# Gram products as three split products of 120 columns each, with a low part of every projected block

## The chip, the cores and the metric

The kernel runs on the 8 NeuronCores of one Trainium2 chip, each core with its own 16 of the 128 graphs and its own copy of the weights. The metric is the device time of the slowest core in microseconds. Engines: PE is TensorE, PEld its weight loads, DVE VectorE, ACT ScalarE, POOL GpSimd, SP SyncE with the DMA queue.

## The reference

For each of 128 graphs of 120 nodes with 512 features, x + layer 1 of the normalised x, and then x + layer 2 of the normalised result. Layer 1 works in the eigenvectors of the graph Laplacian and has an attention over maximum-pooled columns. Layer 2 is the one that the change touches:

```python
z_l = jnp.einsum('bnd,ed->bne', h, W_lang)
z_g = jnp.einsum('bnd,ed->bne', h, W_grav)
v = jnp.einsum('bnd,ed->bne', h, W_V)
zn = z_l / jnp.maximum(jnp.linalg.norm(z_l, axis=-1, keepdims=True), EPS)
A_l = jnp.maximum(jnp.einsum('bnd,bmd->bnm', zn, zn), 0.0) * not_eye
sq = jnp.sum(z_g * z_g, axis=-1, keepdims=True)
d2 = jnp.maximum(sq + jnp.swapaxes(sq, -1, -2) - 2.0 * jnp.einsum('bnd,bmd->bnm', z_g, z_g), 0.0)
A_g = jnp.exp(-d2 / (2.0 * sigma * sigma)) * not_eye
K = w_l * K_l + (1.0 - w_l) * K_g
out = jnp.einsum('bnm,bmd->bnd', K, v)
return jnp.einsum('bnd,ed->bne', out, W_O)
```

K_l and K_g are A_l and A_g, masked and divided by their row sums. The two products of z with itself are the Gram products.

## The kernel before, in words

The first part of the program, some 570 us, finds the eigenvectors on every core and prepares the weights. The second part takes the 16 graphs of a core in four groups of four (`QUAD`). For each group the schedule has 16 slots (`SLOTS`); in a slot the engines do, in a fixed order that every engine walks through by itself, first the stages of layer 1 of the running graphs (`layer1`), and then the parts of layer 2 of the group before (`layer2`), so that layer 1 of one group runs beside layer 2 of another. The second part is therefore six bodies long, and layer 2's Gram products occur in four of them; the last of these has no layer 1 beside it.

Layer 2 is cut into pieces: `T0` to `T3` transpose h, `L0` to `L3` project it on W_lang in four blocks of 128 outputs, `G0` to `G3` on W_grav, `GL` and `GG` are the Gram products, `RL` and `RG` spread a diagonal over the rows by a product with ones, `V0` to `V3` are v, `KT` and `O0` to `O3` the last products. Pieces L, G and V, GL and GG have four parts each. The table `PART_SLOT` puts the parts into slots. The pieces take three banks of PSUM in turn (`rot`, the piece's place in `PIECES` modulo 3): PE waits until a bank is free, raises `full`, and who has read the bank raises `free`.

h is held as two rounded parts, `ht_hi` and `ht_lo` (type F32R, PE's rounded f32), as are the weights; `three` (L1423) then makes a product of hi·hi, lo·hi and hi·lo, one record each in the profile. The low part of h is made on DVE by `low_part` (L1707), after ACT has made the high one (L1529). The projected blocks come out with 480 columns, four graphs of 120. ACT copies each (L1541) to `z_t`, an f32 tile, and frees the bank. L and G blocks share `z_t`: `G0` is copied only when `GL` is full.

A Gram part is one graph: four products of one 128x120 block of `z_t` with itself, added up in the bank (L1454). They are in true f32, of which one product is two records, each with its weight load. `GL` waits before its first part until all blocks of `L` are taken, `GG` the same for `G`. ACT copies the finished Gram, DVE takes the diagonal (L1658 of `GL`, L1666 of `GG`), and later multiplies with the spread one (L1680).

Within a slot DVE does layer 1's stages first, then for the pieces that are complete in that slot the low part of a T piece or the residual of an O piece, and then the vector steps of layer 2. The piece `L0` is complete in slot 7, `L1` to `L3` in slot 8, `G0` and `GL` in slot 10, `G1` to `G3` and `RL` in slot 12, `GG` in slot 14.

Of the kernel before, what the change touches and what calls it, by code (L numbers as in the profile page):

```python
# [6 lines left out]
F32, F32R, BF16 = mybir.dt.float32, mybir.dt.float32r, mybir.dt.bfloat16  # L7
ACT = mybir.ActivationFunctionType
# [7 lines left out]
B, N, D = 128 // CORES, 120, 512  # L16
HID = 128
P = 128
# [812 lines left out]
QUAD = 4  # L831
QUADS = B // QUAD
DC = D // P
# [3 lines left out]
QN = QUAD * N  # L837
# [67 lines left out]
def vector_steps(slot):  # L905
    return [v for v in VECTOR_SLOT if VECTOR_SLOT[v] == slot]
# [62 lines left out]
def build(nc, x, adj, w, out):  # L969
    with ExitStack() as ctx:  # L970
        def sb(name, shape, dt=F32, c=ctx):
            return c.enter_context(nc.sbuf_tensor(name, shape, dt))

        def sem(name):
            return ctx.enter_context(nc.semaphore(name))
# [7 lines left out]
        ident, ones = keep.ident, keep.ones  # L983
# [15 lines left out]
        with ExitStack() as solver:  # L999
# [263 lines left out]
        rs2, sh2 = [sb(f"rs2_{i}", [N, QUAD]) for i in range(2)], [sb(f"sh2_{i}", [N, QUAD]) for i in range(2)]  # L1263
        h2 = sb("h2", [N, 2, D])
        ht = [sb("ht_hi", [P, DC, QUAD, N], F32R), sb("ht_lo", [P, DC, QUAD, N], F32R)]
        zz = sb("z_t", [P, DC, QUAD, N])
        vv = sb("v", [N, QUAD, D])
        gl, gg = sb("gram_l", [N, QUAD, N]), sb("gram_g", [N, QUAD, N])
        ta, tc = sb("work_a", [N, QUAD, N]), sb("work_c", [N, QUAD, N])
# [4 lines left out]
            "max0", "max1", "exp0", "exp1", "rsum", "scaled", "pt0", "pt1", "ptc0", "ptc1", "wy", "z", "uz", "x1",  # L1274
            "stats", "aggr", "eps", "rstd", "shift")}
        M = {n: sem("b_" + n) for n in (
            "h", "sq_l", "diag_l", "diag_g", "dist", "exp", "mix", "pow", "chain", "ones", "high")}
        s_xin = [[sem(f"s_xin{k}_{i}") for i in range(QUAD)] for k in range(2)]
        s_store = [sem(f"s_store{i}") for i in range(QUAD)]
        full, free = [sem(f"b_full{i}") for i in range(BANKS)], [sem(f"b_free{i}") for i in range(BANKS)]  # L1280
        bank = Bank(full, free)
        CHAIN = 13

        with ExitStack() as own:
# [3 lines left out]
            rot = pb[5:8]  # L1288
# [66 lines left out]
            def _(pe):  # L1355
# [67 lines left out]
                def three(bk, x_t, w_t, start, stop):  # L1423

                    for n, (a, b) in enumerate(((0, 0), (1, 0), (0, 1))):
                        last = nc.tensor.matmul(bk, x_t[a], w_t[b], start=(start and n == 0), stop=(stop and n == 2))  # L1426
                    return last

                def layer2(p, part, t):

                    q = t - 2 if p in LATE else t - 1
                    bk = rot[bank.of(p)]
                    if part == 0:
                        bank.wait_free(pe, p, t)
                    k = int(p[1]) if p[1].isdigit() else 0
                    if p[0] == "T":
                        pe.wait_ge(M["h"], q * QUAD + (k + 1))
                        for c in range(DC):
                            last = nc.tensor.transpose(bk[:, c * N:(c + 1) * N], h2[:, k % 2, c * P:(c + 1) * P],
                                                       ident[0:N, 0:N])  # L1440
                    elif p in ("L0", "L1", "L2", "L3", "G0", "G1", "G2", "G3"):
                        if p == "L0" and part == 0:
                            for tp in ("T2", "T3"):
                                bank.wait_taken(pe, tp, t)
                        w_t = wl_t if p[0] == "L" else wg_t
                        last = three(bk[:, 0:QN],
                                     [w_t[0][:, part, k * P:(k + 1) * P], w_t[1][:, part, k * P:(k + 1) * P]],
                                     [h[:, part, :, :].rearrange("p a n -> p (a n)") for h in ht], part == 0, part == DC - 1)
                    elif p in ("GL", "GG"):
                        if part == 0:  # L1450
                            for e in range(1, DC):
                                bank.wait_taken(pe, f"{p[1]}{e}", t)
                        for e in range(DC):
                            last = nc.tensor.matmul(bk[0:N, part * N:(part + 1) * N], zz[:, e, part, :], zz[:, e, part, :],  # L1454
                                                    start=(e == 0), stop=(e == DC - 1))
                    elif p[0] == "V":
                        if part == 0 and bank.of(p) != bank.of(f"T{k}"):
                            bank.wait_taken(pe, f"T{k}", t - 1 if p in LATE else t)
                        last = three(bk[0:N, :], [h[:, part, k, :] for h in ht],
                                     [wvo[0][:, part, :], wvo[1][:, part, :]], part == 0, part == DC - 1)  # L1460
                    elif p in ("RL", "RG"):
                        pe.wait_ge(M["diag_l" if p == "RL" else "diag_g"], q + 1)
                        src = ta if p == "RL" else tc
                        last = nc.tensor.matmul(bk[0:N, 0:QN], ones[0:N, 0:N], src[:, :, :].rearrange("p a n -> p (a n)"),
                                                start=True, stop=True)
                    elif p == "KT":
                        if t == QUADS + 1:

                            pe.wait_ge(M["exp"], q + 1)
                            warm_products(nc, keep.idle, bA, WARM_LAST)  # L1470
                        pe.wait_ge(M["mix"], q + 1)
                        for i in range(QUAD):
                            last = nc.tensor.transpose(bk[0:N, i * N:(i + 1) * N], ta[:, i, :], ident[0:N, 0:N])
                    else:
                        if k == 0:
                            bank.wait_taken(pe, "KT", t)
                        bank.wait_taken(pe, f"V{k}", t if k == 3 else t - 1)
                        last = nc.tensor.matmul(bk[0:N, :], kt[:, k, :], vv[:, k, :], start=True, stop=True)  # L1478
                    if part == PARTS[p] - 1:
                        last.then_inc(full[bank.of(p)], 1)  # L1480
# [11 lines left out]
            def _(act):  # L1492
                A = nc.scalar.activation
# [23 lines left out]
                def layer2(p, t):  # L1517

                    bk = rot[bank.of(p)]
                    k = int(p[1]) if p[1].isdigit() else 0  # L1520
                    if p[0] in "O" or p in ("RL", "RG"):
                        return
                    bank.wait_full(act, p, t)
                    if p == "G0":
                        bank.wait_full(act, "GL", t)
                    quad = bk[0:N, 0:QN].rearrange("p (a n) -> p a n", a=QUAD)
                    wide = bk[:, 0:QN].rearrange("p (a n) -> p a n", a=QUAD)
                    if p[0] == "T":
                        A(ht[0][:, :, k, :], wide, ACT.Copy).then_inc(M["high"], 1)  # L1529
                        return  # L1530
                    elif p in ("L0", "L1", "L2", "L3", "G0", "G1", "G2", "G3"):
                        dst, src = zz[:, k, :, :], wide
                    elif p == "GL":
                        dst, src = gl[:, :, :], quad
                    elif p == "GG":
                        dst, src = gg[:, :, :], quad
                    elif p[0] == "V":
                        dst, src = vv[:, k, :], bk[0:N, :]
                    elif p == "KT":
                        dst, src = kt[:, :, :], quad  # L1540
                    A(dst, src, ACT.Copy).then_inc(free[bank.of(p)], 1)  # L1541
# [28 lines left out]
            def _(dve):  # L1570
                V = nc.vector
# [135 lines left out]
                def low_part(p, t):  # L1707
# [3 lines left out]
                    V.tensor_tensor(ht[1][:, :, k, :], rot[bank.of(p)][:, 0:QN].rearrange("p (a n) -> p a n", a=QUAD),  # L1711
                                    ht[0][:, :, k, :], ALU.subtract).then_inc(free[bank.of(p)], 1)

                def residual(p, t, par):

                    k = int(p[1])
                    bank.wait_full(dve, p, t)
                    V.tensor_tensor(x1[par][:, k, :], rot[bank.of(p)][0:N, :], x1[par][:, k, :], ALU.add)\
                        .then_inc(free[bank.of(p)], 1)

                def body(t, par, first, second, third):
                    for slot in range(SLOTS):
                        for i, s in stages(slot, first, second):
                            layer1(t, par, i, s)
                        for p in complete_in(slot, second, third):
                            if p[0] == "T":
                                low_part(p, t)
                            elif p[0] == "O":
                                residual(p, t, par)
                        if third and slot < len(LATE_STEPS):  # L1730
                            layer2(LATE_STEPS[slot], t - 1)
                        if second:
                            for step in vector_steps(slot):
                                layer2(step, t)
# [38 lines left out]
```

## Time and profile before

| | |
|---|---|
| median of 3 runs | 940.04 us (939.44 to 940.61) |
| the profiled execution's own time | 938.93 us |
| its span on the slowest core (core 1) | 937.1 us; the cores lie from 928.8 to 937.1 |
| PE busy | 789.1 us, 84% of the span |
| DVE busy | 703.1 us, 75% |
| ACT busy | 332.1 us, 35% |
| granted TensorE clock of core 1, mean over the span | 0.896 |
| matmuls at L1454 (`z_t` with itself) | 256 records, 29.1 us busy, 268 ns each |

The span runs from the first to the last instruction on one core; the time also holds what lies around it. Busy times are sums of an engine's own instructions. Matmuls overlap one another, so that the pace of a stream of them is read from the starts and not from the length of one (268 ns for a record that follows its forerunner by far less). [...]

### The profile page before, as it was taken

How to read it: one execution, taken by the hardware profiler on the slowest of the kernel's cores; microseconds unless marked ns; L12 is line 12 of the kernel's file. 1: busy time of each engine (PE TensorE's matmuls, PEld its weight loads, DVE VectorE, ACT ScalarE, POOL GpSimd, SP SyncE). 2: the span in 40 equal slices, each digit the busy share in tenths (PEclk: the TensorE clock that was granted, in tenths of full speed). 3: DMA queues.
4: the chain of work that ended last, by engine and by line, in shares of the span. 5: the costliest groups of instructions: out<-in, count | busy, mean ns of one | idle time of the engine just before them, and what ended most of it. 6: DMA issues, size and time to landing. Idle time of an engine off the chain costs nothing. (4 is left out here: it accounts for less than half of the span.)

```text
span 937.1 us, 16202 instructions; the slowest of 8 cores (928.8 to 937.1 us)
## 1 busy us (share of the span) xinstructions
PE 789.1 (84%) x4080; PEld 564.9 (60%) x4080; DVE 703.1 (75%) x4869; ACT 332.1 (35%) x1028; POOL 208.0 (22%) x712
## 2 busy tenths in 40 slices
PE   0699999999999995656538757989999999999797
PEld 0576666666777774555423344547775776777485
DVE  1589999999999998989999995564367357536504
ACT  0244444444444442424421341333233223223321
POOL 0245555555444443111210020000000000000000
PEclk9779999999999997555558956999999999999999
DMA  9300000000000000102000002000002000200101
GB/s 171 88 2 2 1 2 2 2 2 2 2 1 3 1 2 2 45 1 90 1 1 0 1 0 85 0 1 1 1 1 84 2 1 1 85 1 1 43 1 42
DMA packets 11223, 18.10 MB, mean 19 GB/s; under 512 B 2441, under 2 KB 3075, under 8 KB 11131
## 3 DMA queue, kind: packets, MB, share of 16 engines
q1 hardware_dynamic: 11131, 17.07, 7.0%
q8 instruction: 33, 0.54, 0.2%
q14 instruction: 59, 0.48, 0.2%
HBM read 13.14 MB, written 3.93 MB: 18 GB/s over the span
## 5 line engine op out<-in xcount | busy, mean ns | idle before, releaser
L58 PE MATMUL hh_warm<-idle 128*128 128x256 bf16 x610 | 111.7, 285 | 21.2 <-DVE junk L308 21.2
L58 PEld LDWEIGHTS hh_warm<-idle 128*128 128x128 bf16 x610 | 52.1, 101 | 39.1 <-DVE junk L308 21.5
L641 DVE SCALAR_TENSOR_TENSOR pivot_table<-q_inv,fold_noff,pivot_table 120x12 f32<-120x12 f32 (+1 forms) x354 | 68.7, 236 | 0.0
L268 PE MATMUL hh_matrix<-u_row,vn_row 1*120 1x120 f32 x236 | 56.4, 319 | 7.9 <-DVE u_row L390 5.1
L287 ACT ACTIVATE y_scaled<-hh_y,off_and_ab_inv 120x119 f32<-120x119 f32 (+58 forms) x118 | 36.8, 312 | 73.9 <-DVE junk_y L370 73.9
L1343 POOL TENSOR_TENSOR rs<-ve,half_power 120x1 f32<-120x1 f32 x16 | 8.8, 548 | 239.2 <-DVE ve L1623 239.2
L636 DVE RECIPROCAL q_inv<-pivot_table 120x12 f32<-120x12 f32 (+1 forms) x354 | 59.6, 209 | 0.1
L268 PEld LDWEIGHTS hh_matrix<-u_row,vn_row 1*120 1x120 f32 x236 | 34.1, 182 | 38.7 <-DVE u_row L390 38.7
L252 PE MATMUL hh_y<-mat_a,hh_c_xcol 120*120 120x120 f32 x236 | 55.8, 319 | 1.2 <-POOL hh_c_xcol L223 1.2
L279 ACT ACTIVATE hh_c_norm<-hh_c_s,half_power 120x1 f32<-120x1 f32 x118 | 34.8, 295 | 61.4 <-DVE junk L336 61.4
L215 POOL TENSOR_TENSOR qt<-qt,q_add 120x120 f32<-120x120 f32 x118 | 52.9, 448 | 15.0 <-ACT q_add L297 8.2
L1068 PE MATMUL front_y<-w,front_ht 128*120 128x128 f32 x128 | 33.0, 439 | 18.1 <-ACT front_ht L1053 18.1
L252 PEld LDWEIGHTS hh_y<-mat_a,hh_c_xcol 120*120 120x120 f32 x236 | 34.6, 186 | 19.1 <-ACT mat_a L293 10.6
L264 PE MATMUL hh_matrix<-mat_a,ident 120*120 120x120 f32 x236 | 45.2, 274 | 0.0
L269 PE MATMUL hh_matrix<-vn_row,u_row 1*120 1x120 f32 x236 | 44.6, 269 | 0.0
L1068 PEld LDWEIGHTS front_y<-w,front_ht 128*120 128x120 f32 x128 | 28.0, 316 | 24.0 <-ACT front_ht L1053 24.0
L1510 ACT ACTIVATE prob<-bank,nmax 128x256 f32<-128x256 f32 x64 | 29.5, 473 | 36.6 <-DVE nmax L1597 36.6
L297 ACT ACTIVATE q_add<-hh_r,hh_c_vcn 120x120 f32<-120x120 f32 x118 | 42.0, 356 | 0.3
L293 ACT ACTIVATE mat_a<-hh_matrix 120x118 f32<-120x118 f32 (+58 forms) x118 | 26.0, 221 | 41.2 <-PE hh_matrix L269 41.2
L1541 ACT ACTIVATE z_t<-bank 128x480 f32<-128x480 f32 x32 | 18.1, 578 | 59.1 <-PE bank L1426 31.1
L1611 DVE SCALAR_TENSOR_TENSOR zt<-bank,bn,xo 120x512 f32<-120x512 f32 x16 | 12.0, 750 | 35.3 <-PE bank L1414 35.3
L1414 PE MATMUL bank<-prob_t,gt 128*120 128x512 f32 x64 | 32.4, 631 | 6.5 <-DVE prob_t L1608 6.5
(443 smaller groups left out, 2305.8 us busy)
## 6 DMA issues: line engine op xcount, KB each, us to landing
front_x<-in_x SPq DMA_DIRECT2D x1, 3840.0 KB, 24.2
x<-in_x SPq DMA_DIRECT2D x16, 240.0 KB, 4.2
out<-x SPq DMA_DIRECT2D x16, 240.0 KB, 2.7
raw<-in_L_gnn_W_lang SPq DMA_DIRECT2D x1, 1024.0 KB, 6.6
raw<-in_L_gnn_W_grav SPq DMA_DIRECT2D x1, 1024.0 KB, 5.5
raw<-in_L_gnn_W_O SPq DMA_DIRECT2D x1, 1024.0 KB, 7.8
raw<-in_L_gnn_W_V SPq DMA_DIRECT2D x1, 1024.0 KB, 10.1
w<-in_L_gnn_W SPq DMA_DIRECT2D x2, 256.0 KB, 24.7
```

Source lines behind the costliest of these rows:

```text
L58: nc.tensor.matmul(bank[:, 0:WARM_COLUMNS], idle[:, 0:P], idle[:, 0:WARM_COLUMNS], start=True, stop=True)
L215: G.tensor_tensor(qt[:, :], qt[:, :], q_add[:, :], ALU.subtract).then_inc(hh["qt"], 1)
L252: nc.tensor.matmul(ps_y[0:N, 0:N], c["xcol"][:, 0:1].to_broadcast([N, N]), mat[:, 0:N], start=True, stop=True).then_inc(hh["y"], 1)
L264: nc.tensor.matmul(ps_m[0:N, 0:N], ident[0:N, 0:N], mat[:, 0:N], start=True, stop=False)
L268: nc.tensor.matmul(ps_m[0:N, 0:N], vn_row[:, :], u_row[:, 0:N], start=False, stop=False)
L269: nc.tensor.matmul(ps_m[0:N, 0:N], u_row[:, :], vn_row[:, 0:N], start=False, stop=True).then_inc(hh["upd"], 1)
L279: A(c["norm"][:, :], c["s2"][:, :], ACT.Sqrt, bias=keep.half_power[0:N, 4:5]).then_inc(hh["norm"], 1)
L287: A(ys[:, rest], ps_y[0:N, rest], ACT.Copy, scale=pair_inv[:, 0:1]).then_inc(hh["ys"], 1)
L297: A(q_add[:, :], ps_r[0:N, 0:N], ACT.Copy, scale=c["vcn"][:, 0:1]).then_inc(hh["qm"], 1)
L636: V.reciprocal(qinv[g][:, 0:per], table[:, i - 1, part[g]]).then_inc(s_inv[g], 1)
L641: V.scalar_tensor_tensor(table[:, i, part[g]], qinv[g][:, 0:per], fold_e2[:, i - 1:i], table[:, i, part[g]], ALU.mult, ALU.add).then_inc(s ...
L1068: last = nc.tensor.matmul(front.yb[0:N, 0:HID], htf[:, c, :], w1[:, c, :], start=(c == 0), stop=(c == DC - 1))
```

## The change

The tile `z_t` becomes two, `z_t_hi` and `z_t_lo`, both rounded. ACT's copy out of the bank writes the high part and raises a new semaphore, `b_z_hi`, instead of freeing the bank. DVE waits for it, subtracts the high part from the bank into the low part and frees the bank. A Gram part's four f32 products become four times `three`.

```diff
--- before.py
+++ after.py
@@ -1263,7 +1263,7 @@
         rs2, sh2 = [sb(f"rs2_{i}", [N, QUAD]) for i in range(2)], [sb(f"sh2_{i}", [N, QUAD]) for i in range(2)]
         h2 = sb("h2", [N, 2, D])
         ht = [sb("ht_hi", [P, DC, QUAD, N], F32R), sb("ht_lo", [P, DC, QUAD, N], F32R)]
-        zz = sb("z_t", [P, DC, QUAD, N])
+        zz = [sb(f"z_t_{part}", [P, DC, QUAD, N], F32R) for part in ("hi", "lo")]
         vv = sb("v", [N, QUAD, D])
         gl, gg = sb("gram_l", [N, QUAD, N]), sb("gram_g", [N, QUAD, N])
         ta, tc = sb("work_a", [N, QUAD, N]), sb("work_c", [N, QUAD, N])
@@ -1274,7 +1274,7 @@
             "max0", "max1", "exp0", "exp1", "rsum", "scaled", "pt0", "pt1", "ptc0", "ptc1", "wy", "z", "uz", "x1",
             "stats", "aggr", "eps", "rstd", "shift")}
         M = {n: sem("b_" + n) for n in (
-            "h", "sq_l", "diag_l", "diag_g", "dist", "exp", "mix", "pow", "chain", "ones", "high")}
+            "h", "sq_l", "diag_l", "diag_g", "dist", "exp", "mix", "pow", "chain", "ones", "high", "z_hi")}
         s_xin = [[sem(f"s_xin{k}_{i}") for i in range(QUAD)] for k in range(2)]
         s_store = [sem(f"s_store{i}") for i in range(QUAD)]
         full, free = [sem(f"b_full{i}") for i in range(BANKS)], [sem(f"b_free{i}") for i in range(BANKS)]
@@ -1451,8 +1451,8 @@
                             for e in range(1, DC):
                                 bank.wait_taken(pe, f"{p[1]}{e}", t)
                         for e in range(DC):
-                            last = nc.tensor.matmul(bk[0:N, part * N:(part + 1) * N], zz[:, e, part, :], zz[:, e, part, :],
-                                                    start=(e == 0), stop=(e == DC - 1))
+                            of_e = [z_part[:, e, part, :] for z_part in zz]
+                            last = three(bk[0:N, part * N:(part + 1) * N], of_e, of_e, e == 0, e == DC - 1)
                     elif p[0] == "V":
                         if part == 0 and bank.of(p) != bank.of(f"T{k}"):
                             bank.wait_taken(pe, f"T{k}", t - 1 if p in LATE else t)
@@ -1529,7 +1529,8 @@
                         A(ht[0][:, :, k, :], wide, ACT.Copy).then_inc(M["high"], 1)
                         return
                     elif p in ("L0", "L1", "L2", "L3", "G0", "G1", "G2", "G3"):
-                        dst, src = zz[:, k, :, :], wide
+                        A(zz[0][:, k, :, :], wide, ACT.Copy).then_inc(M["z_hi"], 1)
+                        return
                     elif p == "GL":
                         dst, src = gl[:, :, :], quad
                     elif p == "GG":
@@ -1711,6 +1712,13 @@
                     V.tensor_tensor(ht[1][:, :, k, :], rot[bank.of(p)][:, 0:QN].rearrange("p (a n) -> p a n", a=QUAD),
                                     ht[0][:, :, k, :], ALU.subtract).then_inc(free[bank.of(p)], 1)
 
+                def low_part_of_z(p, t):
+
+                    k = int(p[1])
+                    dve.wait_ge(M["z_hi"], (t - 1) * 2 * DC + DC * (p[0] == "G") + k + 1)
+                    V.tensor_tensor(zz[1][:, k, :, :], rot[bank.of(p)][:, 0:QN].rearrange("p (a n) -> p a n", a=QUAD),
+                                    zz[0][:, k, :, :], ALU.subtract).then_inc(free[bank.of(p)], 1)
+
                 def residual(p, t, par):
 
                     k = int(p[1])
@@ -1727,6 +1735,8 @@
                                 low_part(p, t)
                             elif p[0] == "O":
                                 residual(p, t, par)
+                            elif p[0] in "LG" and p[1].isdigit():
+                                low_part_of_z(p, t)
                         if third and slot < len(LATE_STEPS):
                             layer2(LATE_STEPS[slot], t - 1)
                         if second:
```

The order of PE's instructions in the first group, at the first part of `GL`, as a difference (`z_t` is the tile before, `z_t_hi` and `z_t_lo` the tiles after; `wg_t` is a projection's weight):

```order
 L1426 MATMUL bank<-ht_lo,wg_t_hi 128x480
-L1454 MATMUL bank<-z_t 120x120 x4
+L1426 MATMUL bank<-z_t_hi 120x120
+L1426 MATMUL bank<-z_t_hi,z_t_lo 120x120
+L1426 MATMUL bank<-z_t_lo,z_t_hi 120x120
```

The three rows repeat four times; one f32 product is one row here and two records in the profile, a rounded one is one row and one record. All 32 Gram parts change in this way.

DVE's order after the change, from the scaling of `prob` in slot 8 to the diagonal of `GL` in slot 10 (`xo`, `prob_t`, `zt`, `phi` and `gp` are of layer 1):

```order
L1605 TENSOR_SCALAR prob<-prob,rsum 128x256 x3
L1719 TENSOR_TENSOR z_t_lo<-bank,z_t_hi 128x480 [waits b_z_hi] x3
L1587 TENSOR_TENSOR xo<-bank,b_all 120x512 [waits a_out]
L1609 COPY prob_t<-bank 128x512 [waits a_pt0]
L1612 SCALAR_TENSOR_TENSOR zt<-bank,bn,xo 120x512 [waits a_wy]
L1590 TENSOR_REDUCE phi<-bank 128x256 [waits a_ph]
L1593 TENSOR_REDUCE gp<-bank 128x256 [waits a_g]
L1719 TENSOR_TENSOR z_t_lo<-bank,z_t_hi 128x480 [waits b_z_hi]
L1659 TENSOR_TENSOR work_a<-gram_l,ident 120x480 [waits b_free2]
```

The low parts of `L1` to `L3` stand between `prob` and `xo`, and that of `G0` ahead of the diagonal; without the two rows of `z_t_lo` the order is that of before.

The same in slot 12, up to the cosines (`gram_l<-gram_l,small,bank`), which wait for `RL`:

```order
L1598 TENSOR_REDUCE nmax<-bank 128x2 [waits a_f1]
L1602 RECIPROCAL rsum<-psum_row 128x4 [waits a_exp1,a_exp0]
L1605 TENSOR_SCALAR prob<-prob,rsum 128x256 [waits a_rsum]
L1605 TENSOR_SCALAR prob<-prob,rsum 128x256 x3
L1719 TENSOR_TENSOR z_t_lo<-bank,z_t_hi 128x480 [waits b_z_hi] x3
L1681 SCALAR_TENSOR_TENSOR gram_l<-gram_l,small,bank 120x120 [waits b_full0]
```

The low parts of `G1` to `G3` stand behind the softmax of a layer 1 graph and ahead of the cosines. The low part of `L0` stands in slot 7 between the statistics of a graph and the row maximum. POOL's and SP's orders are the same as before, and ACT's differs only in the name of the tile.

## Rows read from the trace of the kernel before

**Rows 1.** Busy time of each engine by stage, core 1: stretch, length, busy (count), clock, DMA
```profile
633.00:716.80 83.80, 82.02 (x389) 60.49 (x388) 46.83 (x125) 27.80 (x73) 3.63 (x6) 1.00 0.02 5
716.80:800.20 83.40, 81.64 (x386) 60.04 (x385) 46.53 (x124) 27.55 (x73) 3.21 (x5) 1.00 0.08 24
...
882.00:937.00 55.00, 47.49 (x242) 37.42 (x240) 15.79 (x51) 10.43 (x18) 1.02 (x1) 1.00 0.12 36
```

**Rows 2.** Whom PE waits for, 633 to 937 us: total us, times, longest
```profile
PE bank L1414 <- DVE prob_t L1608: 4.7, 3, 1.8
PE bank L1464 <- DVE work_c L1666: 1.5, 1, 1.5
```

**Rows 3.** Chain that ended last, in order of time: start, us, engine, line, records
```profile
668.21 2.52 PE bank L1454 x24
...
675.70 6.57 PE bank L1426 x30
...
687.87 1.72 PE bank L1414 x4
```

**Rows 4.** Groups by line and form, 540 to 940 us: busy us, mean ns of one
```profile
L1454 PE MATMUL bank<-z_t 128*120 128x120 f32 x256 | 29.1, 268 | 0.0
L1454 PEld LDWEIGHTS bank<-z_t 128*120 128x120 f32 x256 | 29.0, 185 | 3.6 <-issue 2.9
...
L1426 PEld LDWEIGHTS bank<-wvo_hi,ht_hi 128*120 128x120 f32 x64 | 11.6, 182 | 4.7 <-issue 2.3 <-DVE x L1718 0.3
...
L1711 DVE TENSOR_TENSOR ht_lo<-bank,ht_hi 128x480 fp32r<-128x480 f32 x16 | 10.1, 651 | 7.0 <-ACT ht_hi L1529 7.0
...
L1439 PEld LDWEIGHTS bank<-ident,h 120*128 120x128 f32 x64 | 7.1, 141 | 2.0 <-issue 1.9
```

**Rows 5.** PE in order of time: start us, length from first start to last end, records
```profile
671.86 0.60 PE L1387 MATMUL bank<-wo_t,gp 128*128 128x120 f32 x4
...
698.69 0.98 PE L1439 MATMUL bank<-ident,h 120*128 120x120 f32 x8
...
903.30 3.52 PE L1454 MATMUL bank<-z_t 128*120 128x120 f32 x32
```

**Rows 6.** Weight loads in order of time at L1149 and L1150, and that stretch's clock
```profile
385.63 0.19 PEld L1150 LDWEIGHTS w_t<-wl_t_hi,minus_ident 128*128 128x128 f32 x1
...
385.97 0.19 PEld L1150 LDWEIGHTS w_t<-wl_t_hi,minus_ident 128*128 128x128 f32 x1
...
385.40:387.00 1.60, 1.55 (x12) 1.41 (x12) 1.60 (x14) 0.00 (x0) 0.00 (x0) 1.00 0.02 5
```

**Rows 7.** DVE, ACT and PE in order of time, first group, and DVE in the last
```profile
651.97 0.69 DVE L1597 TENSOR_REDUCE nmax<-bank 128x2 f32<-128x512 f32 x1 [1.06 <-PE bank L1394]
...
661.13 0.69 DVE L1586 TENSOR_TENSOR xo<-bank,b_all 120x512 f32<-120x512 f32 x1 [5.04 <-PE bank L1371]
...
671.88 0.66 DVE L1658 TENSOR_TENSOR work_a<-gram_l,ident 120x480 f32<-120x480 f32 x1 [2.95 <-ACT gram_l L1541]
...
679.65 1.14 DVE L1604 TENSOR_SCALAR prob<-prob,rsum 128x256 f32<-128x256 f32 x4
683.11 1.09 DVE L1680 SCALAR_TENSOR_TENSOR gram_l<-gram_l,small,bank 120x120 f32<-120x120 f32 x4 [2.32 <-PE bank L1464]
...
684.72 0.68 DVE L1608 COPY prob_t<-bank 128x512 f32<-128x512 f32 x1
...
659.62 0.57 ACT L1541 ACTIVATE z_t<-bank 128x480 f32<-128x480 f32 x1 [2.05 <-PE bank L1426]
...
670.82 0.57 ACT L1541 ACTIVATE z_t<-bank 128x480 f32<-128x480 f32 x1 [7.52 <-PE bank L1454]
...
682.30 0.57 ACT L1541 ACTIVATE z_t<-bank 128x480 f32<-128x480 f32 x1 [1.79 <-PE bank L1426]
...
682.11 0.97 PE L1464 MATMUL bank<-work_a,ones 120*120 120x480 f32 x2
...
907.98 0.66 DVE L1658 TENSOR_TENSOR work_a<-gram_l,ident 120x480 f32<-120x480 f32 x1 [19.12 <-ACT gram_l L1541]
```

## The prediction

> **What bounds the kernel now.** I read first the busy time of each engine by stage, one stretch for each group of four graphs in which Gram products run [rows 1]. [...] So these stretches are PE's, and DVE has nearly half of each free, or more. Second, whom PE waits for there [rows 2]: the product with `prob_t` waits 4.7 us for DVE in three places, `RG` waits 1.5 us once. The first comes after a group's second Gram, at the end of DVE work that this Gram lets start; the second comes after the last `GG`. No wait of PE lies between a Gram part and the next thing that could swallow its delay. Third, the chain that ended last, in order of time [rows 3]: the Gram products at L1454 are on it, 24 records in 2.52 us. That is 0.105 us a record and, since one f32 product of 120 columns is two records (256 records for 128 products [rows 4]), 0.210 us a product. What is added to these products is therefore added to the time, in all four groups.
>
> **The change, part by part.** *The products.* Each f32 product becomes three of the rounded kind (hi·hi, lo·hi, hi·lo), each with its own weight load. How long does one take, 120 columns against 120 columns? The trace has no stream of that. [...]
>
> I take 0.105 us for the new record, by the load rows, which are the nearest (same 120 columns, same length). A product is then 3 x 0.105 = 0.315 us against 0.210, +0.105 us; four products make a part, +0.42 us; there are 4 parts x 2 Grams x 4 groups = 32 parts: 32 x 0.42 = **+13.4 us**. [...]
>
> [...]
>
> *The copies of ScalarE (ACT).* Same number, same shape (0.57 us [rows 7]), rounded on the way out: nothing. But they no longer free the bank: DVE does, after its own pass.
>
> *The low parts on DVE.* 32 subtractions 128x480 from a bank, the operation that L1711 does for `ht_lo` in 651 ns [rows 4]: 5.2 us a group, 20.8 in all, off the path as long as nobody waits. Banks come free later by some 0.7 us, and DVE stands waiting for ACT's copy with its later work behind it. Place by place, in the first group; the others repeat it. `L0`: behind DVE's statistics comes the row maximum, which waits 1.06 us for PE until 651.97 [rows 7]; 0.65 us fits in. `L1` to `L3`: DVE is idle for 5.04 us until 661.13 and has 1.95 us of work more [rows 7]; the last copy of ACT starts at 659.62, so the low part of `L3` is ready near 660.9, `xo` is due at 661.13. `G0`: its copy on ACT starts at 670.82, after `GL` ended, and takes 0.57; the low part ends at about 672.1, and the diagonal of `GL`, which waited for ACT until 671.88, starts 0.2 us later. From there DVE has no room until the scaling of `prob` ends at 679.65 + 1.14 = 680.79; now 681.0. `G1` to `G3` come behind it, in 2.32 us of idle: the low part of `G1` ends at 681.65, and PE needs that bank for `RL` at 682.11 [rows 7]. It fits by 0.4 us. `G3` is copied by ACT from 682.30 to 682.87, its low part ends at 683.5, and the cosines, which began at 683.11, start 0.45 us late; what DVE does next (a bias, and the copy to `prob_t`, 684.72 to 685.40 [rows 7]) is wanted by the product with `prob_t` at 687.87 [rows 3], 2 us after DVE will have it. In the last group DVE is idle for 19.12 us before the diagonal [rows 7]. So the low parts cost nothing, by 0.4 us at the tightest place; if that cover goes, `RL` waits in three groups.
>
> *The sum.* 938.93 us of the profiled execution + 13.4 = 952.4. The median of the runs shown is 940.04, 1.11 above that execution, so the forecast for a median is 940.04 + 13.4 = **953.5 us**.
>
> **The rivals.** [...] (2) *DVE becomes the bound of `RL`.* It decides from 0.4 us of further delay of DVE between `GL` and the end of `prob`, and each us beyond costs one in each of three groups; with 1.5 us, a little over two operations of 0.65, it is 3 x 1.1 = 3.3 us on top, 956.8. For it: 0.4 us of room behind 9 us of DVE work nearly without a break. Against it: room there is, and a low part is an operation that DVE has done before. [...] (4) *The change does not do what it says* would be products merged or loads shared; the order of instructions lists three products with alternating weights for each old one, so I give it nothing.
>
> **How the numbers follow.** The forecast, loads as the pace and DVE hidden, 0.78; rival 2 at 0.08; rival 3 at 0.04; rival 1 at 0.10, of which 0.06 within 0.2% (about what a measurement of this kernel can tell from no change, 1.9 us) and 0.04 faster. Slower is then 0.90, same 0.06, faster 0.04. The range: from below a record at exactly two cycles a column of load, 0.100 us, +11.5 us, and 1.5 us for the scatter of the runs and the 1.1 between profile and median: 950.0. From above 0.110 us a record, +15.4, with 2.6 us of rival 2's kind of wait: 958.0. That leaves out rivals 1 and 3 and a tail.
>
> **What would show it.** In the changed kernel's profile the Gram products are 384 records 0.105 us apart, PE's busy time in a group is up by 3.4 us in all four, PE's waits are those of before, DVE has 32 more operations of 0.65 us, and `RL` starts without waiting for DVE. [...]

## The result and the profile after

The changed kernel takes 953.02 us in the median of the three runs compared (951.43 to 954.15), the kernel before 939.74 us beside it: a ratio of 1.0145, with a 95% interval of 1.0112 to 1.0178. It is slower, and by well over the 0.2% that the prediction took for no change. A fourth run, of 1000.72 us, was disturbed and is left out; with it the median is 953.59. The profiled execution took 953.02 us, 14.09 more than the one of before. Its slowest core, 7, has a span of 951.2 us.

The stages first, core 7: stretch, length, busy time (count) of PE, PEld, DVE, ACT, POOL, then the granted clock, DMA share and GB/s. The first two are the first two groups and answer to [rows 1]; the last three are pieces of the last group.

```profile
634.00:720.60 86.60, 84.83 (x418) 63.40 (x417) 51.30 (x132) 27.55 (x72) 3.49 (x6) 1.00 0.01 3
720.60:807.30 86.70, 84.94 (x417) 63.38 (x416) 51.22 (x132) 27.55 (x72) 3.21 (x5) 1.00 0.07 23
...
928.00:933.00 5.00, 4.82 (x46) 4.68 (x45) 2.10 (x12) 0.14 (x1) 0.00 (x0) 1.00 0.00 0
933.00:936.50 3.50, 2.16 (x6) 1.42 (x7) 2.28 (x5) 0.43 (x1) 0.00 (x0) 0.82 0.00 0
936.50:945.00 8.50, 7.79 (x36) 5.49 (x35) 3.46 (x19) 2.35 (x4) 0.00 (x0) 0.87 0.00 0
```

The second stretch is 3.30 us longer than that of [rows 1], PE has 3.30 us more to do in it, and DVE 4.69 us more, with eight low parts. In the last group the clock, 1.00 in the mean of that stretch before, is well below 1.00 for a while.

The chain that ended last, in order of time (start, length, engine, line, records), is more exact. After, in the four groups:

```profile
669.48 3.73 PE bank L1426 x36
...
678.24 6.57 PE bank L1426 x30
...
691.20 1.77 PE bank L1414 x4
...
756.20 3.73 PE bank L1426 x36
...
842.93 3.73 PE bank L1426 x36
...
896.85 28.78 PE bank L1426 x156
...
935.39 5.72 PE bank L1426 x18
```

And of before, the rows at the same places of the second, third and last group ([rows 3] has the first):

```profile
751.60 2.52 PE bank L1454 x24
...
834.99 2.52 PE bank L1454 x24
...
922.78 4.19 PE bank L1426 x18
```

The piece that was 24 records in 2.52 us is 36 in 3.73, 0.104 us each. The same place comes back after 756.20 - 669.48 = 86.72 us and 842.93 - 756.20 = 86.73; before, 751.60 - 668.21 = 83.39 and 834.99 - 751.60 = 83.39. That is **3.33 us more in a group**, on all cores where no clock fell. The long rounded records (30 in 6.57 us) and the product with `prob_t` are as before. The last row of either fence is the end of the last group, the `V3` records behind `RG`: the same 18 took 4.19 us and now take 5.72.

The groups of instructions (600 to 952 us; busy us, mean ns of one, idle before):

```profile
L1426 PE MATMUL bank<-z_t_hi 128*120 128x120 f32 x128 | 36.0, 281 | 0.0
L1426 PE MATMUL bank<-z_t_hi,z_t_lo 128*120 128x120 f32 x128 | 34.4, 269 | 0.0
L1426 PE MATMUL bank<-z_t_lo,z_t_hi 128*120 128x120 f32 x128 | 34.4, 268 | 0.0
...
L1426 PEld LDWEIGHTS bank<-z_t_lo,z_t_hi 128*120 128x120 f32 x128 | 23.7, 185 | 0.0
...
L1719 DVE TENSOR_TENSOR z_t_lo<-bank,z_t_hi 128x480 fp32r<-128x480 f32 x32 | 20.7, 655 | 42.7 <-ACT z_t_hi L1532 42.7
```

384 records in place of 256 [rows 4], with loads of 185 ns, as long as the f32 ones were; the 32 low parts are 655 ns each.

Whom PE waits for (633 to 952 us; total, times, longest) has the two rows of [rows 2], with the same numbers, and none with a low part:

```profile
PE bank L1414 <- DVE prob_t L1609: 4.7, 3, 1.8
PE bank L1464 <- DVE work_c L1667: 1.5, 1, 1.5
```

In order of time (start, length, engine), the tight place of DVE in the first group, `RL` on PE there, and PE at the end of the last group:

```profile
673.91 0.66 DVE L1719 TENSOR_TENSOR z_t_lo<-bank,z_t_hi 128x480 fp32r<-128x480 f32 x1 [3.70 <-ACT z_t_hi L1532]
674.49 0.65 DVE L1659 TENSOR_TENSOR work_a<-gram_l,ident 120x480 f32<-120x480 f32 x1
...
683.31 1.22 DVE L1719 TENSOR_TENSOR z_t_lo<-bank,z_t_hi 128x480 fp32r<-128x480 f32 x2
...
684.64 0.97 PE L1464 MATMUL bank<-work_a,ones 120*120 120x480 f32 x2
...
934.34 1.05 PE L1464 MATMUL bank<-work_c,ones 120*120 120x480 f32 x2 [1.52 <-DVE work_c L1667]
...
935.62 0.63 PE L1426 MATMUL bank<-wvo_hi,ht_lo 128*120 128x512 f32 x1
936.04 0.63 PE L1426 MATMUL bank<-wvo_lo,ht_hi 128*120 128x512 f32 x1
...
938.86 0.40 PE L1426 MATMUL bank<-wvo_hi,ht_hi 128*120 128x512 f32 x1
939.09 0.40 PE L1426 MATMUL bank<-wvo_hi,ht_lo 128*120 128x512 f32 x1
```

`RL` has no wait in brackets: the low part of `G1` ended about 683.96, 0.68 us ahead of it. The `V3` records start 0.42 us apart from 935.62, and 0.23 apart from 938.86. That is the half clock, a granted clock of 0.50 (935.30 to 938.60 us), which lasted 3.4 us here: before it fell, PE had run the 48 records of `GG` and then waited 1.52 us ahead of `RG`. It fell 0.9 us after `RG` began. Cores 0, 5 and 6 have the same at this place (on core 6 for 6.8 us), on cores 0 and 6 still within the wait. On these four cores the last group lasts 51.6 to 53.2 us, from the start of its first `L` record to the end of the span; on cores 1 to 4 it lasts 50.2 to 50.5, and before it lasted 46.7 to 47.0 on all eight. Cores 1 to 4 have a half clock of 3.4 us earlier, core 1 in the second group and the others in the third, so that from its first `L` record on every core has exactly one. (The clock also falls at the end of the span, on every core of every kernel here, from 2.2 us ahead of it to 1.4 us behind; that tail is left out in what follows.)

On the slowest cores, 1 before and 7 after, the sum from one group's first `L` record to the next one's reads: 83.39 to 86.72, 83.39 to 86.73 and 78.15 to 79.91, which is +8.4 (the third of before holds a half clock of 3.4 us, near 873 us; cores without one took 76.6 there); the last group 46.86 to 51.70, +4.8; and the first group starts 0.9 us later (646.12 against 645.26). Together 14.1 us.

### The profile page after: what moved, and what is told of

Its sections match the earlier page's. It is cut to its first block and busy times, and to the rows that moved or that the text cites. A ratio compares the mean times of both kernels' runs of the same rounds, so it can differ in the third digit from the quotient of the medians.

```text
span 951.2 us, 16490 instructions; the slowest of 8 cores (943.9 to 951.2 us)
## 1 busy us (share of the span) xinstructions
PE 797.3 (84%) x4208; PEld 574.4 (60%) x4208; DVE 722.9 (76%) x4901; ACT 331.8 (35%) x1028; POOL 208.0 (22%) x712
## 5 line engine op out<-in xcount | busy, mean ns | idle before, releaser
L1719 DVE TENSOR_TENSOR z_t_lo<-bank,z_t_hi 128x480 fp32r<-128x480 f32 x32 | 20.7, 655 | 42.7 <-ACT z_t_hi L1532 42.7
L1532 ACT ACTIVATE z_t_hi<-bank 128x480 fp32r<-128x480 f32 x32 | 18.1, 579 | 65.5 <-PE bank L1426 65.5
```

## The experiments

Three causes could add up to this: the third load of a product, the columns that stream, and DVE's low parts with the later release of a bank. Experiments 1 to 4 take them apart; 5 and 6 follow from what 1 to 4 showed. Each ratio is to runs of the kernel before that were taken beside it, some 940 us.

**1. Half of the columns that move** (`e1_half_moving`):

```diff
-last = three(bk[0:N, part * N:(part + 1) * N], of_e, of_e, e == 0, e == DC - 1)
+few = [z_part[:, e, part, 0:N // 2] for z_part in zz]
+last = three(bk[0:N, part * N:part * N + N // 2], of_e, few, e == 0, e == DC - 1)
...
-V.tensor_reduce(sm[:, 0, :], ta[:, :, :], AX.X, ALU.add).then_inc(M["sq_l"], 1)
+V.tensor_reduce(sm[:, 0, :], ta[:, :, :], AX.X, ALU.max).then_inc(M["sq_l"], 1)
```

> The changed kernel with every Gram product moving only 60 of the 120 columns; the weights stay 120 columns wide, and the other half of each Gram is left out (the row sum of the first diagonal is a maximum instead, same operation and size). Theory, loads set the pace: records stay 0.104 us apart, the time stays that of the changed kernel, 953 us. Rival, columns set it: 60 columns are 0.025 us less a record, 384 records, 9.6 us less, 944 us.

Measured: 960.31 us, ratio 1.0227 (1.0202 to 1.0251). Half the columns gave nothing back: at the full clock the records stay 0.105 us apart and a group lasts 86.7 us, as with all columns. So loads, not columns, are the pace. What no theory had expected are the 7 us on top of the changed kernel. In the profiled execution, 6.4 us longer than the changed kernel's, the slowest core has 1.7 of them in the third group and 4.4 in the last. PE in order of time in the last group (core 3):

```profile
917.92 0.27 PE L1426 MATMUL bank<-z_t_hi 128*120 128x60 f32 x1
918.03 0.29 PE L1426 MATMUL bank<-z_t_hi,z_t_lo 128*120 128x60 f32 x1
918.14 0.38 PE L1426 MATMUL bank<-z_t_lo,z_t_hi 128*120 128x60 f32 x1
918.34 0.39 PE L1426 MATMUL bank<-z_t_hi 128*120 128x60 f32 x1
918.54 0.39 PE L1426 MATMUL bank<-z_t_hi,z_t_lo 128*120 128x60 f32 x1
```

and the stretches around it (columns as in the first fence):

```profile
916.00:918.00 2.00, 2.00 (x21) 2.00 (x20) 0.00 (x0) 0.00 (x0) 0.00 (x0) 1.00 0.00 0
918.00:920.00 2.00, 2.00 (x13) 2.00 (x12) 0.00 (x0) 0.00 (x0) 0.00 (x0) 0.53 0.00 0
920.00:922.50 2.50, 2.50 (x10) 2.22 (x10) 0.88 (x2) 1.03 (x2) 0.00 (x0) 0.50 0.00 0
```

The clock falls to half while PE is busy for 2.00 of 2.00 us and waits for nobody; the records go from 0.105 to 0.200 us. On seven of the eight cores the clock falls within the records of `GL` in this way, on core 5 0.2 us behind them, and on all eight once more in or behind `GG`. The last group lasts 54.3 to 57.3 us.

**2. Half of the weight columns** (`e2_half_weights`), with the same second edit as in 1:

```diff
-last = three(bk[0:N, part * N:(part + 1) * N], of_e, of_e, e == 0, e == DC - 1)
+few = [z_part[:, e, part, 0:N // 2] for z_part in zz]
+last = three(bk[0:N // 2, part * N:(part + 1) * N], few, of_e, e == 0, e == DC - 1)
```

> The changed kernel with every Gram product loading only 60 of the 120 weight columns; 120 columns still move, and the other half of each Gram's rows is left out (the row sum of the first diagonal is a maximum instead). Theory, loads set the pace: a load of half the columns takes 0.053 us, so the columns take over, 0.051 to 0.069 us a record, 0.035 to 0.053 us less for each of 384, 13 to 20 us less than the changed kernel, 933 to 940 us. Rival, columns set it: 0.104 us a record as before, 953 us.

Measured: 934.39 us, ratio 0.9941 (0.9922 to 0.9961).

```profile
L1426 PEld LDWEIGHTS bank<-z_t_hi,z_t_lo 128*60 128x60 f32 x128 | 17.0, 132 | 2.5 <-issue 1.8
```

Loads take 132 ns, records are 0.056 us apart, a group lasts 82.23. The same number of products, with the same columns moving, costs half when half as many weights are loaded. (Half the weights also write half the rows of each Gram; that is not the reason, as experiment 6 writes all of them at 0.055 us a record.) The record is then at the column pace of the long rounded ones: 120 columns in 0.056 us, 0.47 ns each, and 480 in 0.219 us [rows 3], 0.46 ns each.

**3. Two products in place of three** (`e3_two_products`):

```diff
-of_e = [z_part[:, e, part, :] for z_part in zz]
-last = three(bk[0:N, part * N:(part + 1) * N], of_e, of_e, e == 0, e == DC - 1)
+for n in range(2):
+    last = nc.tensor.matmul(bk[0:N, part * N:(part + 1) * N], zz[0][:, e, part, :], zz[n][:, e, part, :],
+                            start=(e == 0 and n == 0), stop=(e == DC - 1 and n == 1))
```

> The changed kernel with two products instead of three, hi by hi and hi by lo; the product lo by hi is left out. Theory, each record costs its 0.104 us and nothing else was added: 128 x 0.104 = 13.3 us less than the changed kernel, 940 us, the time of the kernel before, within 0.3%. Rival, the low parts on DVE or the later release of banks cost some of the 13.8 us: the time stays above the kernel before by that share, 942 us or more.

Measured: 940.1 us, ratio 1.0006 (0.9992 to 1.002); a group lasts 83.36, against 83.39 before. Two rounded records cost what the two records of an f32 product cost. The third one is the whole difference in a group, and the low parts, which are all still made, add nothing to it. In the last group the clock fell at the place of the changed kernel, around `RG`, on cores 0, 3 and 6, and that group lasts 48.4 to 48.7 us there against 47.0 to 47.6 on the others.

**4. The low parts alone** (`e4_low_parts_alone`), with the f32 product of before:

```diff
-zz = [sb(f"z_t_{part}", [P, DC, QUAD, N], F32R) for part in ("hi", "lo")]
+zz = [sb("z_t_hi", [P, DC, QUAD, N]), sb("z_t_lo", [P, DC, QUAD, N], F32R)]
...
-last = three(bk[0:N, part * N:(part + 1) * N], of_e, of_e, e == 0, e == DC - 1)
+last = nc.tensor.matmul(bk[0:N, part * N:(part + 1) * N], zz[0][:, e, part, :], zz[0][:, e, part, :],
+                        start=(e == 0), stop=(e == DC - 1))
```

> The kernel before with the low parts alone: the high part is a copy in f32, the Gram products are the f32 ones of before, DVE makes the low part (which nothing reads) and frees the bank in ACT's place. Theory, DVE's 32 operations are hidden: the time of the kernel before, within 0.2%. Rival, the bank of RL comes free too late: 1 to 3 us more, and RL waits for DVE in the trace.

Measured: 939.86 us, ratio 0.9994 (0.9975 to 1.0013); groups of 83.40 us, and the 32 operations are there with 654 ns each. DVE's part is hidden, and so is the later release of the banks. No core has a half clock in the last group.

**5. No pause ahead of `RG`** (`e5_warm_in_wait`): the changed kernel, with 12 small products on an idle tile before the wait of `RG` in the last group.

```diff
 elif p in ("RL", "RG"):
+    if p == "RG" and t == QUADS:
+        warm_products(nc, keep.idle, bA, WARM_LAST)
     pe.wait_ge(M["diag_l" if p == "RL" else "diag_g"], q + 1)
```

I expected 952 us, an estimate from the changed kernel's slowest core: eight `V3` records start 0.42 us apart at the half clock and not 0.23, some 1.5 us of the changed kernel's 953.

> The changed kernel with 12 of the idle bf16 products that the kernel has for such places, put where PE waits 1.5 us for RG in the last group; they take some 1.3 us of the wait. [...] Rival, the stream of Gram products before it lowers the clock, as it did within the stream with 60 columns: the half clock stays on some cores, and the time stays at 953 us.

Measured: 952.72 us, ratio 1.0139 (1.0121 to 1.0157). In this profile the place is free of it: the chain has the `V3` records again as before, here on core 4,

```profile
937.00 4.18 PE bank L1426 x18
```

and the last group lasts 50.1 to 50.5 us on all eight cores, with no half clock. Cores 1, 2, 3 and 6 have none in any group now. The time cannot be told from the changed kernel's: four cores (0, 4, 5 and 7) have a half clock of 3.4 us between 879 and 887 us in the third group, which then lasts about 81.5 us and not 79.9, and the slowest core, 4, is one of them. So neither the expected time, 952 us, nor the rival's 953 is shown, but the rival's half clock in the last group did not come.

**6. Parts of two bytes** (`e6_bf16_parts`): high and low part in BF16, everything else as in the changed kernel.

```diff
-zz = [sb(f"z_t_{part}", [P, DC, QUAD, N], F32R) for part in ("hi", "lo")]
+zz = [sb(f"z_t_{part}", [P, DC, QUAD, N], BF16) for part in ("hi", "lo")]
```

I expected 934 us and 82.2 us a group, an estimate: with a load as short as that of the two-byte products in the kernel before, 98 ns for 128 columns against 185 for 120 four-byte ones [rows 4], records would follow each other at the 0.056 us of experiment 2, and 384 x 0.048 = 18 us would go from the changed kernel's time.

```profile
L58 PEld LDWEIGHTS bank<-idle 128*128 128x128 bf16 x60 | 5.8, 98 | 1.3 <-issue 0.3
```

> [...] Rival, a fixed cost of each short record whatever its type: 0.104 us a record, 953 us.

Measured: 933.41 us, ratio 0.9931 (0.9919 to 0.9944), faster than both kernels. The loads by form:

```profile
L1426 PE MATMUL bank<-z_t_lo,z_t_hi 128*120 128x120 bf16 x128 | 21.9, 218 | 0.0
...
L1426 PEld LDWEIGHTS bank<-z_t_hi,z_t_lo 128*120 128x120 bf16 x128 | 17.3, 135 | 2.5 <-issue 1.8
```

The load of the same 120 columns takes 135 ns and not 185 (nor the 98 that the estimate took from a load of 128 columns), the records start 0.055 us apart, and a group lasts 82.1 us. By rows that is 64 x 0.105 - 96 x 0.055 = 1.4 us less than before in a group; 83.39 - 82.12 = 1.27 was measured. What it costs in the accuracy of the Gram matrices was not measured.

## Why the prediction came out, step by step

*The record at 0.105 us by its load* held: 103.9 ns in the mean of 384 records. 32 more records in a group (8 parts of four products, one record more each) are 32 x 0.104 = 3.33 us, which is the 3.33 by which three groups grew; the forecast had 3.4, and 13.4 in all. Where no clock fell, the four groups measure 3 x 3.33 + 3.6 = 13.6. The last one grew by the same 3.33 up to the end of DVE's last operation (43.71 us from its first `L` record on core 0 before, 47.04 on core 4 after); the 0.3 on top lie behind that, where only the last stores end, stand in experiments 3 and 4 too, and stay unexplained. That loads are the cause is shown from both sides: half the columns change nothing at the full clock (1), half the weights halve the record (2). The runs with four-byte tiles had records 104 and 56 ns apart; the 56 alone would not tell load from columns, as 120 columns at the pace of the long rounded records (480 in 0.219 us [rows 3], 0.456 ns each) are 55 ns too. With all 120 columns loaded in two bytes (6), by loads 135 ns long in place of 185, a record came every 55. No run shows the load at two cycles a column, 0.100 us, from which the lower end of the range is worked out: four-byte loads of 120 columns went with records 0.104 us apart. Nor does one show the 0.025 us for 60 columns in the rival of experiment 1, or the ends of the 0.051 to 0.069 us expected in experiment 2, which were my estimates: 60 columns at the pace of the long records are 0.027 us, and a record of experiment 2 took 0.056.

*DVE's low parts hidden* held, shown by 4 and 3. The tightest place was looser than I wrote: 0.7 us ahead of `RL`, not 0.4. The diagonal was estimated 0.2 us late: it now starts 1.28 us after the end of `GL` (674.49 against 669.48 + 3.73), and started 1.15 after it before (671.88 against 668.21 + 2.52 [rows 3, 7]), so 0.13.

*The rivals.* Columns as the pace (rival 1) fell with experiment 1 and with the 0.104 us of the record, where 120 columns at the pace of the long ones would be 0.055. `RL` did not wait (rival 2). A fixed rest on top of the load (rival 3) would have made a record longer than the 0.105 us of the f32 ones, and fell with the record too. The trace shows an f32 product as two records, each with its load, and three rounded ones as three, and the kernel got slower, 953.02 us against 939.74.

*What was missed* is the clock. The sum held it at full speed in all groups, as in the stretches of [rows 1]. The third group of the kernel before, of which [rows 1] has no stretch, did not run at it throughout: it lasted 78.15 us on the slowest core, and its stretch has a clock of 0.98.

```profile
800.20:882.00 81.80, 78.47 (x362) 56.63 (x361) 43.11 (x118) 26.27 (x69) 3.21 (x5) 0.98 0.07 21
```

After the change the last group had a half clock on four cores, at a price of 1.2 to 2.8 us (51.6 to 53.2 against about 50.4), and it had none there on any core before. On the slowest core this came beside the predicted 13.4. That the forecast still met the time so closely is luck: the slowest core of before had the half clock in its third group, and the slowest core after had none there, so that 1.5 us in the one stand against 1.3 us in the other. Experiment 5 takes the one in the last group away by filling the pause ahead of `RG`. The pause alone is not it: the kernel before had the same 1.5 us [rows 2] and kept its clock there. Nor is it the longer stream of Gram records: experiment 3, with as many records as before at the same pace, had the half clock on three cores, and experiment 4, with the f32 records and all low parts, on none. As far as one profile of each tells, it takes the pause and, ahead of it, the four-byte rounded Gram products with all 120 weight columns (experiment 2, with 60, had no half clock there). Why some cores have their fall in the third group and others in the last is open; no run here tells it.

## What to carry to other kernels

Count weight loads, not only columns: a narrow product (here 120 columns on 120) that is split into three rounded ones pays three loads, and each load had the length of the f32 one, 185 ns. Here such a split gained only when the load got cheaper as well, with two-byte parts and loads of 135 ns. With many columns for each load it should gain too, which no experiment here tried: with 512 columns, an f32 product (`xo` with `ph_t`, L1376) takes 0.86 us in two records, and three rounded records (`V3`, 0.23 us apart) would take an estimated 0.69. Work added to DVE, which had slack (46.53 us busy of 83.40 in a group [rows 1]), cost nothing here (939.86 us in experiment 4) because its places in the order left room; look for the one place with the least room, and judge it there in time, not in share.

## What the runs showed of the hardware that I had not expected

The granted clock fell in the middle of a stream in which the trace shows no pause of TensorE: in experiment 1 it went from 1.00 to 0.50 with PE busy for 2.00 of 2.00 us, in Gram products with 60 columns for each load of 120. With half the weights as well as with two-byte parts the last group had no half clock on any core, and lasted 45.5 to 45.9 us; why, no run here shows.

The load went with that clock: four-byte loads of 120 columns set a record of 0.105 us at the full clock and 0.200 at the half, in experiment 1.

Taking work away made a kernel slower: experiment 1 has half the columns of the changed kernel in every Gram product, and took 7 us more.
